# Embedding lookups of tile 1 moved behind tile 0's gathers, six more fields of it gathered, and tables split through PSUM

**Profile.** The page is one execution under the profiler, slowest core; times in us unless marked ns, Lnnn a source line. Parts: engine busy times, 40 slices in busy tenths (PEclk is TensorE's granted clock), DMA queues, the critical chain, the costliest instruction groups (busy, mean ns, idle before and its releaser), DMA issues.

```text
span 251.2 us, 5111 instructions
## 1 busy us (share of the span) xinstructions
PE 231.8 (92%) x2092; PEld 208.7 (83%) x2092; DVE 132.6 (53%) x221; ACT 102.7 (41%) x211; POOL 128.3 (51%) x134
## 2 busy tenths in 40 slices
PE   2689979887899988999999999999999999999996
PEld 2637966576789977999988999999898999999895
DVE  6999693445676356673433666443456652512200
ACT  3774053205368334354543263545343623142303
POOL 5888787777777777777777777760000000000000
PEclk9955897999999999999999999999999999999999
DMA  5588100788775677775255777734187774000000
GB/s 179 116 297 342 30 5 9 76 234 243 215 230 135 120 230 231 211 221 176 46 32 163 234 228 216 218 96 51 46 248 245 230 227 132 3 0 0 3 0 0
DMA packets 31402, 35.91 MB, mean 143 GB/s; under 512 B 13384, under 2 KB 17403, under 8 KB 31252
## 3 DMA queue, kind: packets, MB, share of 16 engines
q1 hardware_dynamic: 27348, 34.56, 45.3%
q0 software_dynamic: 4032, 1.04, 5.4%
HBM read 8.18 MB, written 1.28 MB: 38 GB/s over the span
## 4 chain that ended last, share of the span: by engine, by line
PE 73%; SPq 12%; DMA 8%; DVE 2%; ACT 2%; issue 2%; DVEq 0%; ACTq 0%
PE bank L845 30%; PE bank L873 15%; PE bank L861 7%; DMA left<-turned 7%; SPq L379 4%; SPq L390 4%; PE bank L948 3%; PE bank L941 3%; PE bank L832 3%; PE bank L922 2%; PE bank L890 2%; SPq L360 2%; PE bank L916 2%; PE bank L933 1%; DMA b<-in_b 1%
## 5 line engine op out<-in xcount | busy, mean ns | idle before, releaser
L436 POOL DMA_INDIRECT emb<-in_tbl,ids x126 | 127.1, 1009 | 39.5 <-issue 38.1
L845 PE MATMUL bank<-wr,right 117*128 117x128 f32 x768 | 95.8, 278 | 2.4 <-DVE right L637 2.4
L845 PEld LDWEIGHTS bank<-wr,right 117*128 117x128 f32 x768 | 89.5, 192 | 6.1 <-DVE right L637 3.4
L637 DVE TENSOR_TENSOR right<-right,bank 117x1024 f32<-117x1024 f32 x47 | 57.1, 1221 | 22.4 <-DMA right<-turned 21.9
L273 ACT COPY z_sb<-bank 128x320 f32<-128x320 f32 x32 | 23.8, 750 | 51.5 <-PE bank L861 51.5
L873 PE MATMUL bank<-z_sb,w 128*128 128x128 f32 x312 | 39.7, 279 | 0.5 <-ACT z_sb L273 0.5
L273 DVE COPY z_sb<-bank 128x320 f32<-128x320 f32 x32 | 23.2, 730 | 30.7 <-PE bank L861 30.7
L873 PEld LDWEIGHTS bank<-z_sb,w 128*128 128x128 f32 x312 | 36.5, 192 | 2.7 <-issue 2.1
L861 PE MATMUL bank<-diag,x_sb 64*128 64x160 f32 x256 | 25.8, 321 | 2.2 <-issue 0.8
L861 PEld LDWEIGHTS bank<-diag,x_sb 64*128 64x128 f32 x256 | 18.4, 186 | 6.2 <-issue 2.2
L496 ACT ACTIVATE diag<-e_sb,own 128x156 f32<-128x156 f32 x64 | 21.9, 417 | 0.0
(11 more groups left out here) (112 smaller groups left out, 175.2 us busy)
## 6 DMA issues: line engine op xcount, KB each, us to landing
right<-turned SPq DMA_DIRECT2D x94, 234.0 KB
left<-turned SPq DMA_DIRECT2D x45, 78.0 KB
w<-in_w SPq DMA_DIRECT2D x1, 2496.0 KB, 11.8
emb<-in_tbl,ids POOLq DMA_INDIRECT x126, 2.4
e_room<-ext SPq DMA_DIRECT2D x8, 156.0 KB
e_sb<-e_room SPq DMA_DIRECT2D x4, 312.0 KB
wt<-in_wt SPq DMA_DIRECT2D x2, 512.0 KB
z_sb<-in_tbl SPq DMA_DIRECT2D x9, 62.5 KB
```

Source lines behind the costliest of these rows:

```text
L436: nc.gpsimd.indirect_dma_start(out=emb[:, t % NE, f * D:(f + 1) * D], out_offset=None, in_=A[f"tbl_{f}"], in_offset=bass.IndirectOffsetOnA ...
L637: nc.vector.tensor_tensor(right[rc % NR][0:R], right[rc % NR][0:R], ps_left[q % 2][0:R, :].unsqueeze(1).to_broadcast([R, 2, COLS]), ALU.mu ...
L845: last = nc.tensor.matmul(x[:, j * O:(j + 1) * O], prod[:, j * P:(j + 1) * P], wr[0:r, k, :], start=(k == 0 and j == 0), stop=(k == KT - 1 ...
```

**Old kernel.**

| what | value |
|---|---|
| time, median of 3 (lowest, highest) | 252.44 us (250.71, 252.83) |
| the profiled execution: time, span | 252.97 us, 251.2 us |
| PE, PEld busy | 231.8 us (92%), 208.7 us (83%) |
| DVE, ACT, POOL busy | 132.6, 102.7, 128.3 us |
| POOL gathers (L436) | 126, 1009 ns mean, 0.30 us between two |
| PE busy and granted clock, 10 to 20 us | 7.41 us, 0.66 |
| PE busy and granted clock, 20 to 30 us | 10.00 us, 0.66 |
| PE busy and granted clock, 36 to 45 us | 8.94 us, 0.81 |
| PE busy of 160 to 200 us | 39.62 of 40 us, clock 1.00 |

**Computes.**

```python
# ids (512, 39); tbl_f: 9 tables of 1000 rows, 6 of 1250, the rest 12500 or 125000; 16 columns, fp32
e = jnp.stack([tbl_f[ids[:, f]] for f in range(39)], axis=1)      # (512, 39, 16), written out in full
# two CIN layers: outer products of the fields per column d, times W (39*39 -> 128, then 39*128 -> 128)
for W in (W0, W1):
    z  = jnp.einsum('bmd,bnd->bdmn', e, Xi)       # Xi = e at first
    Xi = jnp.einsum('bdp,po->bod', z.reshape(..., 39 * mi), W)
z = concat of both Xi, summed over d               # (512, 256)
h = jnp.maximum(concat([z, dense_ctx]) @ W_top1 + b_top1, 0.0)
h = jnp.maximum(h @ W_top2 + b_top2, 0.0)
y = h @ W_top3
```

**Modification.** Tile 1 looks up only the nine 1000-row fields; its six 1250-row fields are gathered. Its comparisons on DVE and its lookups on TensorE come after tile 0's gathers, in two halves, the last on TensorE inside the first group. In the splits of the tables, TensorE copies the part to be taken off to PSUM (a matmul with the identity), and DVE subtracts from there, in pieces of 512 columns. The unread matmuls ahead of the first turn become 14 where there were 8, and nine more between tile 1's old lookups go. Tile 1 is turned after chunk 1 of its group, no more after chunk 0.

```diff
-UNREAD = 8
+UNREAD = 14
 def turn_chunk(q):
-    return 0 if q < GROUPS else 1
+    return 1
-        looked = [look + mid, look + mid]
+        looked = [look + mid, look]
+        ps_look_part = bank[5:8]
+        ps_mid_part = [bank[5], bank[7]]
...
# DVE
+            def take_rest(out, tbl, banks, done):
+                rows = COLS // D
+                total = tbl.shape[1]
+                for n, r0 in enumerate(range(0, total, rows)):
+                    r1 = min(r0 + rows, total)
+                    last = nc.vector.tensor_tensor(out[:, r0:r1, :], tbl[:, r0:r1, :],
+                                                   banks[n][0:LOOK_P, 0:(r1 - r0) * D].rearrange("p (r d) -> p r d", d=D),
+                                                   ALU.subtract)
+                last.then_inc(done, 1)
...
-            nc.vector.tensor_tensor(look_tbl[:, :, :, :], look_tbl[:, :, :, :], look_parts[:, :, :, 0, :],
-                                    ALU.subtract).then_inc(s_look_rest, 1)
+            dve.wait_ge(s_part_ps, 1)
+            take_rest(flat(look_tbl), flat(look_tbl), ps_look_part, s_look_rest)
...
-            nc.vector.tensor_tensor(mid_parts[:, :, :, 2, :], mid_tbl[:, :, :, :], mid_parts[:, :, :, 1, :],
-                                    ALU.subtract).then_inc(s_mid_rest, 1)
+            dve.wait_ge(s_part_ps, 4)
+            take_rest(part_of(mid_parts, 2), flat(mid_tbl), ps_mid_part, s_mid_rest)
...
-            for n in range(LOOK_S // 2):
-                compare(1, n)
             dve.wait_ge(s_placed, KT)
...
+            dve.wait_ge(s_gather[0][EXT - 2], 16 * gathered(0, CUTS[-3], CUTS[-2]))
+            for n in range(LOOK_S // 2):
+                compare(1, n)
+            take_turned_d(0)
             for n in range(LOOK_S // 2, LOOK_S):
                 compare(1, n)
-            dve.wait_ge(s_mid, 1)
-            for n in range(MID_S):
-                compare_mid(1, n)
-            dve.wait_ge(s_mid, 2)
-            add_parts(1, ps_mid, mid)
-            take_turned_d(0)
...
# TensorE
+            def copy_part(parts, a, banks):
+                there = part_of(parts, a)
+                rows = COLS // D
+                total = there.shape[1]
+                for n, r0 in enumerate(range(0, total, rows)):
+                    r1 = min(r0 + rows, total)
+                    last = nc.tensor.matmul(banks[n][0:LOOK_P, 0:(r1 - r0) * D], ident16[0:LOOK_P, 0:LOOK_P],
+                                            there[:, r0:r1, :], start=True, stop=True)
+                last.then_inc(s_part_ps, 1)
...
-            for m in range(M1):
-                part_of_ctx(m)
+            part_of_ctx(0)
             pe.wait_ge(s_look_ids_sb, len(in_banks(0)) + len(in_banks(1)))
-            look_up(0)
+            pe.wait_ge(s_look_part, 1)
+            copy_part(look_parts, 0, ps_look_part)
+            part_of_ctx(1)
+            pe.wait_ge(s_look_part, 2)
+            pe.wait_ge(s_look_rest, 1)
+            copy_part(look_parts, 1, ps_look_part)
+            pe.wait_ge(s_mid_part, 1)
+            pe.wait_ge(s_look_rest, 2)
+            copy_part(mid_parts, 0, ps_mid_part)
+            part_of_ctx(2)
+            part_of_ctx(3)
+            look_up(0, 0, LOOK_S)
+            pe.wait_ge(s_mid_part, 2)
+            pe.wait_ge(s_mid_rest, 1)
+            copy_part(mid_parts, 1, ps_mid_part)
...
-            look_up(1)
             pe.wait_ge(s_wr_a, len(ps_place))
             pe.wait_ge(s_wr_d, len(ps_place))
             for n in range(UNREAD // 2):
                 unread()
-            look_up_mid(1)
             for n in range(UNREAD // 2):
                 unread()
...
             turn_tile(0)
+            look_up(1, 0, LOOK_S // 2)
...
                     layer1(c)
+                    if c == 1:
+                        look_up(1, LOOK_S // 2, LOOK_S)
```

More of the change, by code:

```diff
@@ L260, in cin_tower, with flat, part_of @@
         turn_order = turn_entries()
+        def flat(tbl):
+            return tbl.rearrange("p n s d -> p (n s) d")
+        def part_of(parts, a):
+            return parts[:, :, :, a, :].rearrange("p n s d -> p (n s) d")
         def turn_bank(*entry):
@@ L282, in cin_tower @@
         s_mid_part = sem("s_mid_part")
+        s_part_ps = sem("s_part_ps")
         s_mid_rest = sem("s_mid_rest")
@@ L749, in _ @@
             dve.wait_ge(s_look_rest, 1)
-            nc.vector.tensor_tensor(look_parts[:, :, :, 2, :], look_tbl[:, :, :, :], look_parts[:, :, :, 1, :],
-                                    ALU.subtract).then_inc(s_look_rest, 1)
+            dve.wait_ge(s_part_ps, 2)
+            take_rest(part_of(look_parts, 2), flat(look_tbl), ps_look_part, s_look_rest)
             for n in range(MID_S // 2, MID_S):
@@ L755, in _ @@
             dve.wait_ge(s_mid_tbl, 16 * NM)
-            nc.vector.tensor_tensor(mid_tbl[:, :, :, :], mid_tbl[:, :, :, :], mid_parts[:, :, :, 0, :],
-                                    ALU.subtract).then_inc(s_mid_rest, 1)
+            dve.wait_ge(s_part_ps, 3)
+            take_rest(flat(mid_tbl), flat(mid_tbl), ps_mid_part, s_mid_rest)
             dve.wait_ge(s_where, 21)
@@ L908, in broadcast_ids, with look_up @@
                     last.then_inc(s_look_ids, 1)
-            def look_up(t):
+            def look_up(t, i0, i1):
                 pe.wait_ge(s_look_part, 2)
                 pe.wait_ge(s_look_rest, 2)
-                for i in range(LOOK_S):
+                for i in range(i0, i1):
                     pe.wait_ge(s_look_hot, t * LOOK_S + i + 1)
@@ L918, in look_up @@
                                                 start=(i == 0 and n == 0), stop=(i == LOOK_S - 1 and n == NL1 - 1))
-                last.then_inc(s_look, 1)
+                if i1 == LOOK_S:
+                    last.then_inc(s_look, 1)
             def unread():
@@ L927, in look_up_mid @@
                 pe.wait_ge(s_mid_rest, 2)
-                if t:
-                    pe.wait_ge(s_look_emb, len(looked[0]))
                 for i in range(MID_S):
@@ L935, in look_up_mid @@
                                                 start=(i == 0 and n == 0), stop=(i == MID_S - 1 and n == NM - 1))
-                    if t and i < MID_S - 1:
-                        unread()
                 last.then_inc(s_mid, 1)
+            def copy_part(parts, a, banks):
[7 more added lines that the diff above has]
+                last.then_inc(s_part_ps, 1)
             def part_of_ctx(m):
@@ L991, in _ @@
             pe.wait_ge(s_turned_d, 2)
-            pe.wait_ge(s_look_emb, len(looked[0]) + NM)
+            pe.wait_ge(s_look_emb, len(looked[0]))
             nc.tensor.matmul(ps_left[0][0:R, :], shift[:, :], turned[0][0:NF, 0, :], start=True, stop=True).then_inc(s_left_first, 1)
```

**Estimate beforehand.** The prediction took the end to follow tile 0's turn, with TensorE nearly always busy from about 75 us. It summed 252.44 + 0.5 (later turn) + 0.3 (six more gathers) = 253.2 us, range 249.4 to 256.2.

**Effect.** New time over old: 1.0217, so slower.

The changed kernel takes 257.58 us (median of 10 runs, 255.63 to 260.29), the kernel before 251.69 us beside it (250.71 to 253.63): ratio 1.0217, 95% interval 1.0169 to 1.0265. It is slower, and more than the forecast range allowed. A ratio leaves out the few executions over 1.5% above their kernel's fastest, so it can differ a little from the quotient of the medians. The profiled execution of the changed kernel is one of its quicker ones (255.74 us, span 253.9 us, 1.8 us under the median), and that of the kernel before is one of its slower ones (252.97 us, 1.3 us above its median). So the two traces differ by 2.7 us of span and account for about half of the 5.9 us between the medians.

The account below looks back on a forecast made before the run.

Parts of the forecast that it names:

- Tile 0's turn 0.5 us later: Start of the kernel: tile 0 turned near 45.6 us instead of 45.05, adding 0.5 us to the end.
- the handshake: Before tile 0's turn: part copies, DVE subtractions and ScalarE casts alternate, each step about 1 to 1.5 us; context parts to 26.7.
- the end follows tile 0's turn: From about 75 us TensorE is nearly always busy, so the end follows tile 0's turn, unless later gathers come too late.
- six more gathers: POOL: 7.5 us more, less 2 to 4 of stretching; last gather about 172 us, tile 3's turn mostly has slack; 0.3 us.
- The faster end that was named: Copies keep TensorE's clock high, lookup and first placings run twice as fast, turn at 42.6 us, kernel 250.0 us.

**Why the prediction was wrong.**

The forecast was 253.2 us in a range of 249.4 to 256.2, with 0.30 on slower by over 1%. Measured were 257.58 us against 251.69 for the kernel before, ratio 1.0217.

**The main cause.** Two parts of the change cost time, and each gave some back when it alone was undone. The first is the split of the tables through PSUM, which uses up the saving at the start. With the subtractions reading SBUF again and all else changed, tile 0 was turned at 40.48 us instead of 45.42, and the kernel took 253.95 us (ratio to before 1.0074, interval 1.0045 to 1.0102). The second is the later turn of tile 1, which starts its transfers late. With that turn alone moved back, the kernel took 255.18 us (1.0101, 1.0049 to 1.0152). Both intervals lie under that of the changed kernel (1.0169 to 1.0265), but they overlap each other, so which part weighs more is not shown.

The two do not add: with both undone it took 254.00 us (1.0059, 1.0020 to 1.0098). By the ratios the turn alone gives back 2.9 us, the split alone 3.6, both 4.0. The changed kernel itself, repeated beside the kernel before, had a ratio of only 1.0149 (1.0037 to 1.0261); measured from there the three give back 1.2, 1.9 and 2.3 us, within the noise. The kernel before with the later turn alone took 253.66 us (1.0036, 0.9992 to 1.0081), also within it. So the direction rests on the first measurement of the changed kernel and on its profile, and the sizes are unsure.

**Tile 0's turn 0.5 us later: right, in place and in size.** The forecast took the handshake between TensorE's copies, DVE's subtractions and ScalarE's casts as eating what tile 1's lookups leave free. The first lookup moved from 20.84 to 27.25 us (26.7 was forecast), the turn from 44.88 to 45.42 us. The weights were forecast to be placed between 37.5 and 39.3 us, and were at 38.6.

**The step that failed: the end follows tile 0's turn, "unless a later tile's gathers come too late".** That was named as the only exception, and the sum had no term for the moved turn of tile 1. In the profile it is the largest one. Tile 1 is turned at 81.92 us, not 79.17; its first load is issued at 84.69 us, not 81.94; TensorE then waits 1.08, 1.10 and 1.94 us for products of tile 1, where the kernel before waits 0.53, 0.47, 0.43 and 0.45 us. From the first product of layer 1 to the last group's the changed kernel took 171.85 us, before 169.63; with the old turn alone back, 169.94. The forecast took TensorE to be nearly always busy from 75 us on. In the kernel before it was busy for only 18.12 us of 80 to 100 us, and what it waited for there were just these products of tile 1. Nor does an earlier turn of tile 0 bring an earlier end: with both parts undone tile 0 was turned at 39.91 us, 5 us before the 44.88 of the kernel before, and the kernel was 1.9 us slower.

**The gathers: the size was right for this kernel, by luck of the late start.** For six more gathers 0.3 us were counted, with the last one near 172 us and a wait of some 3 us on ScalarE. The last one was issued at 170.53 us, and tile 3's rows came with 0.39 us of waiting on ScalarE and none on TensorE. But the queue of gathers was close to being the limit. With the split and the later turn both undone, in a profile of the longest execution, TensorE waited 2.34 us for tile 1's rows, and ScalarE 2.30 us for tile 3's; leaving the six 1250-row fields of tile 1 out altogether (part of the computation is then missing) gave 248.44 us, against 253.30 for the kernel before beside it (0.9840, 0.9741 to 0.9940).

**The faster end that was named: its condition did not come.** It was to come if the copies kept TensorE at its high clock, with the turn at 42.6 us. The granted clock of 12 to 30 us was 0.54, under the 0.62 of before, and it rose to the upper level (2.4 GHz) only after 30 us, where in the kernel before it had by 27. During the handshake TensorE stood still for 0.86 and 1.77 us between short copies.

**What stays open.** The profiled executions differ by 2.8 us, the medians by 5.9. The changed kernel's executions with a mean clock of 0.953 or 0.960 took 255.63 to 257.10 us, those at 0.934 to 0.947 took 258.06 to 260.29 us. In the repeat one at 0.934 took 258.95 us, but three at 0.940 to 0.946 took 255.9 to 256.0. So a low mean clock goes with the long executions but does not make one by itself. Matmuls put into the waits for tile 1 kept every mean clock at 0.953 or above and gave 256.14 us, no better than 255.98 for the changed kernel beside it. Where the clock fell in the longest was not caught in a profile.

The spread between executions is not explained either. With the SBUF subtractions back, ten of eleven lay within 1.1 us, but the kernel before, which has them too, ranged from 250.21 to 256.34 us in 31 executions. Two further parts of the change were never undone: the fourteen unread matmuls, which TensorE was still in for 1.8 us after tile 0's rows had been copied, and the new place of tile 1's lookups. What of the 1.9 us that stay with both parts undone belongs to them, and what to the gathers alone, is open.

**What to carry to other kernels.**

Freeing one engine from a lock is worth what the chain behind it can take up: here tile 0's last gather was issued 2.9 us sooner than with SBUF subtractions (34.78 against 37.67 us), but the wait for placed weights hid that, and the freeing itself put a chain of crossings between TensorE, DVE and ScalarE in front of the lookup. Before moving work off an early stage, look at the next queue in line: here each gather costs 1.25 us of POOL (0.94 and 0.30 between), and six more of them swallowed a start 5 us earlier. And ask of a stage that only feeds transfers (here the turn) what its place does to them, even when the engine that does it is busy anyway: what came late here was not its own work, but the transfers behind it.

**What the runs showed of the hardware.**

**Gathers beside subtractions.** With both operands of the subtractions put back in SBUF, the two gathers issued while the first two subtractions ran (15.71 and 19.09 us) took 1.76 and 1.98 us. In the changed kernel, with one operand in PSUM, the two that ran beside them (16.93 and 20.79 us) took 0.94 us each. The Trainium skill, "SBUF — State Buffer", section "SBUF: two separate sides", says that VectorE and GpSimd share a pair of ports, taken as an exclusive lock by a VectorE instruction with two SBUF inputs if the GpSimd side reads SBUF. The trace agrees: the change does free the gathers. The subtractions themselves cost little more from PSUM: 1.48 us in three pieces against 1.36 us in one.

**The clock can fall after short waits.** In the kernel with both parts undone, the granted clock fell to its lower level (1.2 GHz) at 91 us and came back at 98, after TensorE had been idle for 0.47 and 1.88 us around eight matmuls. In the same profile it fell at 77 us within a wait of 2.34 us, and the sixteen matmuls of the turn behind it took 3.41 us, 1.98 in the kernel before. In the repeat of the changed kernel it fell after waits of 1.17 and 1.06 us (0.63 from 93 to 96 us). In the changed kernel's first profile nearly the same waits (1.08 and 1.10 us) left it at 1.00. The Trainium skill, "TensorE: Matmul & The Clock Gate", section "HAM oscillation — how this bites in real kernels", tells of waits for DMA, each longer than the sixteen matmuls ahead of it, that throttle the clock so that the next work starts cold. The sixteen matmuls of 3.78 us in place of 2.05 agree with the cold start; the wait ahead of them, 1.88 us, was shorter than such a group, and here the measurement decides. The cost then vanished in a later wait, as the repeat shows: its span was 254.1 us with the drop, 253.9 without.
